# Nine filtered products: one add moved from GpSimd to VectorE, and the residual added by a TensorE identity round

**Trace summary.** One profiled execution on the slowest core, in us unless ns is written; L12 is line 12 of the kernel. 1 busy time (PEld: TensorE's weight loads), 2 busy tenths in 40 slices (PEclk: granted clock), 3 DMA queues, 4 the chain that ended last, 5 costly groups with the idle time before them and its releaser, 6 DMA issues.

```text
span 4564.0 us, 94801 instructions
## 1 busy us (share of the span) xinstructions
PE 3816.3 (84%) x39110; PEld 1888.2 (41%) x39110; DVE 3275.7 (72%) x4470; ACT 2080.9 (46%) x3591; POOL 3547.4 (78%) x2284
## 2 busy tenths in 40 slices
PE   7998488888888888888888888888888888888887
PEld 4666334333433334434343343443333333333333
DVE  5666477777777777777777777777777777777775
ACT  7998334434434444444443444443444434443432
POOL 4222288888888888888888888888888888888887
PEclk9999577888778787787877877878888888878888
DMA  9998455555556555555555555555655555555543
GB/s 306 374 370 324 75 109 119 115 112 117 121 110 123 115 114 123 110 119 118 115 123 111 118 117 111 118 119 112 121 114 113 123 111 117 118 112 112 121 98 86
DMA packets 221838, 623.69 MB, mean 137 GB/s; under 512 B 38400, under 2 KB 124448, under 8 KB 221408
## 3 DMA queue, kind: packets, MB, share of 16 engines
q0 software_dynamic: 83040, 360.38, 41.6%
q1 hardware_dynamic: 138368, 257.26, 17.7%
HBM read 257.86 MB, written 154.14 MB: 90 GB/s over the span
## 4 chain that ended last, share of the span: by engine, by line
DMA 56%; POOL 30%; issue 7%; PE 3%; ACT 2%; DVE 1%; SPq 0%; POOLq 0%; ACTq 0%; DVEq 0%
DMA prod<-prod 48%; POOL prod L359 21%; POOL xin L350 5%; POOL z L359 4%; DMA prod<-in_x 3%; DMA conv_sums<-prod 3%; PE banks L869 2%; DMA xin<-in_x 1%; PE banks L791 1%; ACT prod L416 1%; ACT x L407 1%; ACT banks L514 0%; DVE col L642 0%; ACT xin L449 0%; DVE prod L720 0%
## 5 line engine op out<-in xcount | busy, mean ns | idle before, releaser
L359 POOL TENSOR_TENSOR prod<-prod 128x896 f32<-128x896 f32 x1120 | 2563.5, 2449 | 566.3 <-DMA prod<-prod 525.1
L720 DVE SCALAR_TENSOR_TENSOR prod<-x,cfn,banks 128x896 f32<-128x896 f32 x2016 | 2295.8, 1143 | 753.3 <-PE banks L848 717.6
L869 PE MATMUL banks<-z,w2t 64*64 64x448 f32 x16128 | 2254.2, 666 | 147.0 <-ACT banks L514 146.1
L869 PEld LDWEIGHTS banks<-z,w2t 64*64 64x64 f32 x16128 | 731.9, 164 | 987.5 <-issue 924.5
L848 PE MATMUL banks<-ut,sel 54*64 54x448 bf16 x8064 | 901.0, 428 | 268.8 <-DVE prod L720 267.0
L848 PEld LDWEIGHTS banks<-ut,sel 54*64 54x64 bf16 x8064 | 285.2, 120 | 920.3 <-DVE prod L720 519.9
L487 ACT ACTIVATE us<-banks 112x144 bf16<-112x144 f32 x224 | 65.5, 292 | 1216.3 <-DVE banks L692 1216.3
L514 ACT ACTIVATE banks<-x,par 64x448 f32<-64x448 f32 x896 | 567.5, 633 | 57.1 <-PE banks L858 42.0
L823 PEld LDWEIGHTS banks<-swbd,x 128*112 128x112 f32 x3584 | 447.6, 201 | 126.2 <-issue 126.2
L359 POOL TENSOR_TENSOR z<-prod 128x896 f32<-128x896 f32 x224 | 468.9, 2094 | 34.0 <-POOL prod L359 3.0
L823 PE MATMUL banks<-swbd,x 128*112 128x18 f32 x3584 | 492.6, 274 | 0.0
(11 more groups left out here) (125 smaller groups left out, 2108.4 us busy)
## 6 DMA issues: line engine op xcount, KB each, us to landing
prod<-prod POOLq DMA_DIRECT2D x224, 896.0 KB, 10.1
prod<-in_x SPq DMA_DIRECT2D x224, 448.0 KB, 5.8
xin<-in_x POOLq DMA_DIRECT2D x448, 224.0 KB, 4.9
out<-fin SPq DMA_DIRECT2D x448, 224.0 KB, 5.8
conv_sums<-prod POOLq DMA_DIRECT2D x224, 224.0 KB, 5.3
iin<-conv_sums SPq DMA_DIRECT2D x224, 224.0 KB, 2.5
fin<-in_L_conv_w SPq DMA_DIRECT2D x2, 144.0 KB, 10.2
z<-in_L_conv_w POOLq DMA_DIRECT2D x2, 144.0 KB, 8.6
```

Of the source, the lines that this page charges most:

```text
L359: nc.gpsimd.tensor_tensor(dst, a, b, ALU.add).then_inc(added, 1)
L720: nc.vector.scalar_tensor_tensor(prod[:, j % 2, k], x1[:, slot, q * ROWS + k // K:q * ROWS + k // K + ROWS, k % K:k % K + W], cfn[:, slot, ...
L869: i = nc.tensor.matmul(acc[olo:ohi, t, 0:HR * W], w2t[lo:hi, d, :], z[lo:hi, j % 2, HR * g:HR * g + HR, d:d + W], start=False, stop=d == F ...
```

**Timings so far.**

- profiled execution: 4565.79 us, span 4564.0 us
- TensorE (PE): busy 3816.3 us, 84%
- GpSimd (POOL): busy 3547.4 us, 78%
- VectorE (DVE): busy 3275.7 us, 72%
- ScalarE (ACT): busy 2080.9 us, 46%
- chain that ended last: DMA 56%, POOL 30%, issue 7%, PE 3%, ACT 2%, DVE 1%

**Task.**

```python
# layer 0: x is (32, 64, 112, 112)
o = conv3x3(sign(x + b0), scale * sign(w))          # then batch norm over (0, 2, 3)
o = batchnorm(o) + x + b1
x1 = where(o > 0, o, alpha * o) + b2
# layer 1
s  = filter_norm(einsum('bchw,tc->bthw', x1, sw) + sb, axis=1)       # nine taps per pixel
cf = filter_norm(mlp(x1.mean(axis=(2, 3))).reshape(B, C, 9), axis=2) # nine taps per channel
out = 0
for idx in range(9):
    i, j = idx // 3, idx % 3
    out += pad(x1)[:, :, i:i+H, j:j+W] * s[:, idx:idx+1] * cf[:, :, idx, None, None]
a = where(out >= 0, out, 0.1 * out)
return x1 + conv1x9(a, w2) + bias2
```

**Change tried.** Product 4 is written back over its spread tap in PSUM and VectorE adds it to product 5 (`merge`); GpSimd makes five adds, two of which move to the next turn, ahead of the wait for the summing DMA; that DMA is issued before the one that adds x. The zero round and ScalarE's seeding go; a tenth round of the 1x9 convolution multiplies x1 by an identity, and the bias is added at the eviction. The rounds of the convolution are spread over taps 1 to 8. PReLU goes from behind product 2 to behind product 6, the normalization of the filter from behind product 6 to behind product 7, and ScalarE squares before it negates.

```diff
--- before.py
+++ after.py
@@ -41,7 +41,8 @@
     UROW = PARTS * SROW
     UPAD = 64
     USTRIDE = ROWS * UPAD
-    ADDS = 6
+    ADDS = 5
+    KEPT = 4
     MROW = (MID + 1) * TAPS
     BN_EPS = 1e-5
     STD2 = 2.0 / (K * K)
...
@@ -222,6 +223,10 @@
             value = i * each + more
             if value > 0:
                 eng.wait_ge(what, value)
+
+        def product_of(j, k):
+
+            return prod[:, j % 2, k - (k > KEPT)]
 
         def place(j):
 
@@ -358,35 +363,32 @@
             def add(dst, a, b):
                 nc.gpsimd.tensor_tensor(dst, a, b, ALU.add).then_inc(added, 1)
 
-            def fold_last(j):
-                p = [prod[:, j % 2, k] for k in range(TAPS)]
-                until(pool, products, j, TAPS, 6)
-                add(p[4], p[4], p[5])
-                until(pool, products, j, TAPS, 8)
-                add(p[6], p[6], p[7])
+            def fold_first(j):
+                until(pool, products, j, TAPS, 7)
+                until(pool, merged, j, 1, 1)
+                add(product_of(j, 5), product_of(j, 5), product_of(j, 6))
+
+            def fold_rest(j):
                 until(pool, products, j, TAPS, 9)
+                add(product_of(j, 7), product_of(j, 7), product_of(j, 8))
                 until(pool, added, j, ADDS, 2)
-                add(p[6], p[6], p[8])
-
-            def fold_rest(j):
-                p = [prod[:, j % 2, k] for k in range(TAPS)]
+                add(product_of(j, 5), product_of(j, 5), product_of(j, 7))
                 until_of_two(pool, joined, j, 16)
-                add(p[2], p[2], p[3])
-                until(pool, added, j, ADDS, 3)
-                add(p[4], p[4], p[6])
+                add(product_of(j, 2), product_of(j, 2), product_of(j, 3))
                 if there(j - 2):
                     until(pool, conv1_done, j - 2, 1, 1)
-                until(pool, added, j, ADDS, 5)
-                add(z[:, j % 2, :, PAD:PAD + W], p[2], p[4])
+                until(pool, added, j, ADDS, 4)
+                add(z[:, j % 2, :, PAD:PAD + W], product_of(j, 2), product_of(j, 5))
 
             def turn(j):
                 if there(j - 1):
                     fold_rest(j - 1)
+                if there(j):
+                    fold_four(j)
                 if there(j + LEAD + 1):
                     add_x(j + LEAD + 1)
                 if there(j):
-                    fold_four(j)
-                    fold_last(j)
+                    fold_first(j)
 
             pipeline(pool, turn)
 
@@ -420,6 +422,8 @@
                 act.wait_ge(const_made, 2)
                 act.wait_ge(par_loaded, 16 * 2 * (NPAR - 1))
                 nc.scalar.activation(ident[:, :], ident_f[:, :], ACT.Copy).then_inc(setup_ready, 1)
+                for lo, hi in HALVES:
+                    nc.scalar.activation(eye[lo:hi, :], ident_f[lo:hi, lo:hi], ACT.Copy)
                 nc.scalar.activation(sel[:, :, :], sel_f[:, :, :], ACT.Copy).then_inc(setup_ready, 1)
 
             def sign_turn(s):
@@ -453,7 +457,7 @@
                 slot, q = place(j)
                 until_of_two(act, x_added, j, 32)
                 until(act, products, j - RING + 1, TAPS, TAPS)
-                until(act, seeded, j - RING, 1, 1)
+                until(act, conv1_done, j - RING, 1, 1)
                 nc.scalar.activation(x1[:, slot, q * ROWS + 1:q * ROWS + ROWS + 1, 1:W + 1], xin[:, j % 2], ACT.Relu,
                                      bias=P_B2, scale=-1.0).then_inc(relu_done, 1)
 
@@ -502,19 +506,8 @@
                 until(act, conv1_done, j, 1, 1)
                 if there(j - 2):
                     until_of_two(act, out_stored, j - 2, 32)
-                nc.scalar.activation(fin[:, j % 2].rearrange("p t h w -> p t (h w)"), acc[:, :, 0:HR * W], ACT.Copy).then_inc(fin_ready, 1)
-
-            def seed(j):
-
-                slot, q = place(j)
-                until(act, opened, j, 1, 1)
-                for t, (lo, hi) in enumerate(HALVES):
-                    for g, (olo, ohi) in enumerate(HALVES):
-                        top = q * ROWS + 1 + HR * g
-                        i = nc.scalar.activation(acc[olo:ohi, t, 0:HR * W].rearrange("p (r w) -> p r w", r=HR),
-                                                 x1[lo:hi, slot, top:top + HR, 1:W + 1], ACT.Identity,
-                                                 bias=par[lo:hi, NPAR - 1:NPAR])
-                i.then_inc(seeded, 1)
+                nc.scalar.activation(fin[:, j % 2].rearrange("p t h w -> p t (h w)"), acc[:, :, 0:HR * W], ACT.Identity,
+                                     bias=P_BIAS2).then_inc(fin_ready, 1)
 
             def hidden(i):
                 until_image(act, h_ready, i, 1, 1)
@@ -534,12 +527,10 @@
                 a = j + LEAD
                 if there(j - 3):
                     finish(j - 3)
+                if there(a - 1):
+                    square(a - 1)
                 if there(a):
                     negated(a)
-                if there(j - 2):
-                    seed(j - 2)
-                if there(a - 1):
-                    square(a - 1)
                 if there(j + 1):
                     take_turned(j + 1)
                 if there(a + 1):
...
@@ -711,18 +701,25 @@
                 if k == 0 and q == 0:
                     until_image(dve, cf_made, j // PER, 1, 1)
                     until_image(dve, halo_done, j // PER, 2, 2)
-                if there(j - 2):
+                if there(j - 2) and k != KEPT:
                     if k < 2:
                         until_of_two(dve, joined, j - 2, 16)
                     else:
-                        until(dve, added, j - 2, ADDS, {2: 6, 3: 4, 4: 6, 5: 1, 6: 5, 7: 2, 8: 3}[k])
+                        until(dve, added, j - 2, ADDS, {2: 5, 3: 4, 5: 5, 6: 1, 7: 3, 8: 2}[k])
                 until(dve, wide_ready, j, TAPS, k + 1)
+                spread = wide[:, (j * TAPS + k) % 2, :, 0:W]
                 nc.vector.scalar_tensor_tensor(
-                    prod[:, j % 2, k], x1[:, slot, q * ROWS + k // K:q * ROWS + k // K + ROWS, k % K:k % K + W],
-                    cfn[:, slot, k:k + 1], wide[:, (j * TAPS + k) % 2, :, 0:W], ALU.mult, ALU.mult).then_inc(products, 1)
+                    spread if k == KEPT else product_of(j, k),
+                    x1[:, slot, q * ROWS + k // K:q * ROWS + k // K + ROWS, k % K:k % K + W],
+                    cfn[:, slot, k:k + 1], spread, ALU.mult, ALU.mult).then_inc(products, 1)
+
+            def merge(j):
+                until(dve, products, j, TAPS, KEPT + 2)
+                nc.vector.tensor_tensor(product_of(j, KEPT + 1), product_of(j, KEPT + 1),
+                                        wide[:, (j * TAPS + KEPT) % 2, :, 0:W], ALU.add).then_inc(merged, 1)
 
             def leaky(j):
-                until(dve, added, j, ADDS, 6)
+                until(dve, added, j, ADDS, 5)
                 rows = z[:, j % 2, :, PAD:PAD + W]
                 nc.vector.scalar_tensor_tensor(rows, rows, 0.1, rows, ALU.mult, ALU.max).then_inc(leaky_done, 1)
 
@@ -750,25 +747,28 @@
                 for k in range(TAPS):
                     if work:
                         product(j, k)
-                    if k == 2 and ahead:
-                        prelu(a)
                     if k == 4 and normed:
                         sum_squares(a - 1)
+                    if k == KEPT + 1 and work:
+                        merge(j)
+                    if k == 5 and there(j - 1):
+                        leaky(j - 1)
                     if k == 6 and normed:
                         inverse(a - 1)
+                    if k == 6 and ahead:
+                        prelu(a)
+                    if k == 6 and cf:
+                        cf_deviation((j + 1) // PER)
+                    if k == 7 and normed:
                         norm_filter(a - 1)
                     if k == 7 and normed:
                         rest_part(a - 1)
+                    if k == 7 and cf:
+                        cf_inverse((j + 1) // PER)
                     if k == 8 and normed:
                         low_part(a - 1)
-                    if k == 6 and a % PER == PER - 1 and ahead:
+                    if k == 8 and a % PER == PER - 1 and ahead:
                         sum_image(a // PER)
-                    if k == 6 and cf:
-                        cf_deviation((j + 1) // PER)
-                    if k == 5 and there(j - 1):
-                        leaky(j - 1)
-                    if k == 7 and cf:
-                        cf_inverse((j + 1) // PER)
                     if k == 8 and cf:
                         cf_finish((j + 1) // PER)
 
@@ -842,32 +842,29 @@
             def spread_tap(j, k):
                 if k == 0:
                     until(pe, ut_ready, j, 1, 1)
-                until(pe, products, j, TAPS, k - 1)
+                if k == KEPT + 2:
+                    until(pe, merged, j, 1, 1)
+                else:
+                    until(pe, products, j, TAPS, k - 1)
```

(35 more changed lines are left out.)

**Effect.** Slower: a run takes 5.1% more time than it did.

The changed kernel took 4799.71 us (median of 4 runs, 4788.04 to 4807.01) beside 4567.53 us for the kernel before: ratio 1.0508, 95% interval 1.048 to 1.0537. It is 5% slower, where the forecast was 6% faster.

What follows compares the result with a forecast made beforehand. GpSimd's loop through the summing transfer bound the 17.9 us turn; afterwards three loops meet near 16.0 to 16.5 us, taken as 16.7. Gaining 1.2 us in 224 turns, about 265 us, gives 4305 us, range 4210 to 4430.

Steps and rivals of the forecast that it cites:

- The GpSimd loop shrinks: Second stage, each turn: with an earlier transfer and one add fewer, transfer, two adds and z take 16.8 us at most.
- Three loops meet near 16.0 to 16.5 us, I take 16.7: Second-stage turn: GpSimd's loop, a z-VectorE-adds loop (16.3 us) and TensorE (16.0) nearly tie; 1.2 us gained per turn.
- to about 16.0 us: TensorE's busy time per turn, from 15.3 us: a tenth fp32 round at 1.13 us replaces a zero round of 0.4.
- 1.1 us by estimate, not the bound: VectorE's merge adds 1.1 us to 13.3 busy, with some 0.5 of exposed waiting: 15 us per turn, not the bound.
- The strongest way to slower: TensorE really holds the turn; its larger work and waits for VectorE make it 18.3 us: 4660 us; chance slower 0.08.

**Why the prediction was wrong.**

**Main cause.** The change took the turn away from GpSimd and the summing DMA and gave it to a loop in which TensorE and VectorE work one after the other, and TensorE's clock falls to 1.2 GHz for part of nearly every turn of that loop. The changed kernel took 4800 us against 4568, with a mean turn of 19.1 us; its two turns that ran at 2.4 GHz throughout took 17.0. The low clock thus costs 2.1 us a turn, some 470 us in 224 turns (an estimate), twice what the change lost. About half of it hangs on one wait for VectorE, the one for the filter's low part: with that wait filled by nine repeated spreads, and nothing else changed, the kernel took 4591 us (ratio to before 1.0058 for 1.0508), at a granted clock of 0.91 for 0.85. So 209 us of the 232 lost came back with more TensorE work, not less. In that run the 48 turns of 165 at full clock took 17.0 us too, and the others, which still had a low stretch, brought the mean to 18.1: that is why no gain was left.

**The GpSimd loop shrinks: right.** The forecast was that an earlier transfer and one add fewer would take that loop off the turn. DMA and GpSimd went from 86% of the chain to 8%, and GpSimd no longer waits for the transfer. The forecast's sum of 16.8 us for it has two slips that nearly cancel. It counts the last add, into z, with the 0.87 us that the chain shows of it, where the add takes 2.09, and it takes the transfer from a long turn (11.66 us, where the median from issue to landing was 10.1). What shortened the loop most was the transfer: 7.7 us after the change, and with three adds of 2.1 us some 14 us for the loop, an estimate. But the turn can only fall to the next loop.

**"Three loops meet near 16.0 to 16.5 us, I take 16.7": wrong, the failing step.** The forecast gave each engine a loop of its own and took the longest, with TensorE's slow clock inside a loop that doesn't bind. There are only two PSUM tiles for the spread taps, so TensorE can't run ahead of VectorE by more than two taps. From the end of the filter's low part to product 4, TensorE's work sets the pace (spatial rows, identity round, three rounds of the convolution, spreads); from product 4 to the low part VectorE's does (merge, leaky step, PReLU, norm). The turn is their sum, and what slows TensorE in its stretch slows the turn. The chain shows it: TensorE 54% and VectorE 28%, in turns. The change put work on each side: PReLU and the norm into VectorE's stretch, the merge too, and four rounds instead of the zeros and one round ahead of spread 4 into TensorE's. The size of the failure is 19.1 us for 16.7. At the high clock the sum of the two stretches is 17.0, so the alternation by itself costs 0.3 us and the low clock, which it lets through to the turn, 2.1. That the time at full clock comes so near the forecast is partly luck, as the forecast got there by other loops.

**TensorE "to about 16.0 us" of work: the sum of busy time was near (15.4 measured), its clock and place were not thought through.** The forecast took the clock of before as a mean factor. It is one of two levels, and where the low one falls decides. Before, it fell on about 7 us of a 17.9 us turn (0.80 is 40% of the time at half speed, an estimate from the mean) and the turn was GpSimd's. Repeating spread 0 twice more in that kernel left its time the same (ratio 0.9991), so TensorE had room, and 20 of its 166 turns took 17.0 us at a mean clock of 0.76 to 0.80, where the changed kernel reached 17.0 at 1.00 alone. After, the low clock fell on 5.7 us of 19.1 (from 0.85), a shorter stretch, but with the identity round and the spreads inside it and VectorE waiting for each. With the wait filled it was 3.3 us of 18.1: 2.4 us less at half speed is 1.2 us, and the turn fell by 1.0. The Trainium skill, in "TensorE: Matmul & The Clock Gate", section "A second HAM failure mode: psum-queue depth-cycling", describes a TensorE that idles briefly between groups of matmuls while it cycles through PSUM and swings between half and full clock. The traces agree: rounds of 1.77 and 0.93 us in the same turn.

**The placement: undoing either half takes the loss back, mostly through the clock.** With only the convolution's rounds put back behind taps 3 to 8 the kernel took 4553 us (ratio 0.9983), with only VectorE's PReLU and norm (and ScalarE's order) put back 4566 us (1.0009), with both 4572 us (1.0021). At one clock the first is worth 0.8 us a turn (16.2 for 17.0), the second only 0.2 (16.8) and both 0.3 (16.7); the mean turns fell by 1.0 to 1.2 us, as less time at the low clock came with it (0.88, 0.86 and 0.88 for 0.85). They don't add. PReLU in its old place comes while a GpSimd add is under way and takes 2.05 us for 1.06; with both put back it has 10% of the chain, 2 us a turn, with VectorE's work alone 2%.

**The merge "1.1 us by estimate, not the bound": size right, role wrong.** It takes 1.086 us, and at nearly equal clocks (0.92 and 0.91, waits filled in both) leaving it out is worth 217 us, 0.97 us in each of 224 turns, and 1.1 us (15.9 for 17.0) in the turns of those two runs at full clock: it is on the path in full. Yet leaving it out of the changed kernel as it is made that 294 us slower (5094 us), since the clock fell to 0.75. Filled to the end, that kernel took 4374 us. A test that only takes the merge away would have told the wrong sign.

**The strongest way to slower was the right place and too small.** It named TensorE's larger work at that or a lower clock, with waits for VectorE, at 4660 us and a chance of 0.08. The mean clock rose and the time was 4800: not the mean, but the loop that the low stretch lies in, decided.

Open: why exactly the clock falls where it does. In the changed kernel 121 of 196 low stretches began within 4 us behind the wait for the filter's low part, and with that wait filled 65 did; the 75 about the wait for the merge stayed (74), and no run filled that one. Partial filling (1.27 of 1.8 us left) gave 1% at most, full filling gave 4.4% in the changed kernel and 14% without the merge. No run took the identity round out alone.

**What to carry to other kernels.**

When two engines pass tiles through a ring of two, add up the stretches that each sets between the points where they meet, instead of taking the longest engine; move work into the stretch in which the other engine sets the pace. Before removing the loop that bounds a kernel, ask where TensorE's low clock lies and whether the next loop pays it. An ablation that changes TensorE's waits changes its clock too: compare it at an equal granted clock before a cost is read from it, by filling the wait with repeated matmuls, or by comparing only the turns of both traces that ran at the high clock throughout.

**What the runs showed of the hardware.**

The same turn of the same kernel took 17.0 us at a granted clock of 1.00 and 20.3 at 0.83. Useless matmuls in a wait made the kernel faster: 1.7 us of repeated spreads per turn took 4800 to 4591 us, and 5094 to 4374 us in the kernel without the merge. The effect isn't gradual: three repeats gave 4755 and 5095 us.

A spread of four 64x448 bf16 matmuls that takes 0.38 us alone takes 0.19 us more per repeat: forty in a row took 2.06 us.

PReLU on VectorE, an fp32 scalar_tensor_tensor of 128x896 with both tensors in SBUF, and GpSimd's add of the same size waited for each other, and the one that came second paid. PReLU took 1.06 us when both started together, and the add 2.99 for 2.09; PReLU took 2.13 us when it came 1.2 us before an add's end, and ended 0.95 us behind it. The product that reads one operand from PSUM stayed at 1.14.
